# A gated attention block with an expert layer: scores in four row strips, 25 of 36 weight units split in the second phase, and values and gates in four buffers

## What was changed

The two score rounds now each take one half of the heads in four row strips of 32 rows, which write four PSUM banks (two of them are halves of the banks of the transposes). 25 of the 36 weight units move to the second phase, where eight buffers are loaded from its start and ScalarE and VectorE split one unit a step from its first step on. V, the gates G and the keys KZ have four buffers (V and KZ lie in the space of weights that come later), and ScalarE takes V and G out of PSUM earlier in its step. ScalarE copies the last quarter of the scores ahead of the normalization of the next tile. The state product of every other tile stands at the beginning of the value product's step, one step later than before. The spare rows are written in the first phase, and the first 12 output tiles between the shared tiles.

```diff
-UP, DOWN = 0, 2 * (E + 1)
+UP, DOWN = 0, 2
+N1 = 11
+NW = NU - N1
...
-            G = s1("G", [P, 2, D])
+            G = s1("G", [P, 4, D])
...
-            bT = ps("bT", [P, 2 * KC, P], F32, c1)
+            bTQ = ps("bTQ", [P, 2, 2 * KC, P], F32, c1)
+            bT, bQT = bTQ[:, 0], bTQ[:, 1]
...
+            bX = bTQ[:, :, :, :].rearrange("p b k n -> p (b k) n")[:, KC:3 * KC, :]
...
+            def strip_scores(r, j, a):
+
+                return bS[j][:, 2 * r + a, :] if j < 2 else bX[:, 2 * (j - 2) + a, :]
...
-                return Idx(s - FIRST) if 0 <= s - FIRST < NU else None
+                return Idx(s - FIRST) if 0 <= s - FIRST < N1 else None
...
# ScalarE, first phase: V ahead of the scores' copies, G ahead of the value product's
+                    w = tile_of(ROT)
+                    if w is not None:
+                        act.wait_ge(proj_vg, w.at(1, 1))
+                        wait(act, pvt, w.at(1, -3))
+                        nc.scalar.activation(V[:, w.slot(4), :, 0::3, :], heads_of(bVG[:, 0:D]), ACT.Copy,
+                                             scale=1.0 / WS).then_inc(v_done, 1)
...
+                    if w is not None:
+                        wait(act, rg_done, w.at(1, -3))
+                        nc.scalar.activation(G[:, w.slot(4), :], bVG[:, D:2 * D], ACT.Silu, scale=1.0 / WS
+                                             ).then_inc(g_done, 1)
...
# VectorE, first phase
-                    for a in range(2 - r):
-                        vec.tensor_tensor(sim[:, 8 * r + 4 * a:8 * r + 4 * a + 4, :], bS[a][:, :, :],
-                                          const("tri").unsqueeze(1).to_broadcast([P, 4, P]), ALU.mult
+                    tri = const("tri").unsqueeze(1)
+                    vec.tensor_tensor(sim[:, 8 * r:8 * r + 4, :].rearrange("p (b a) n -> p b a n", b=2),
+                                      bSS[:, :, 2 * r:2 * r + 2, :],
+                                      tri.unsqueeze(1).to_broadcast([P, 2, 2, P]), ALU.mult).then_inc(masked, 1)
+                    if r == 0:
+                        vec.tensor_tensor(sim[:, 4:8, :], bX, tri.to_broadcast([P, 4, P]), ALU.mult
                                           ).then_inc(masked, 1)
...
# TensorE, first phase
-                    for c in range(KC):
-                        for a, k_t in ((0, QT[:, KC + c, :]), (1, KO[:, c, :])):
-                            for j in range(2):
-                                q = slice(32 * (2 * r + j), 32 * (2 * r + j) + 32)
-                                z = mm(bS[j][:, 2 * c + a, :], k_t[q, :], QT[q, c, :], start=True, stop=True)
+                    for a, k_t in ((0, QT[:, KC + r, :]), (1, KO[:, r, :])):
+                        for j in range(4):
+                            q = slice(32 * j, 32 * j + 32)
+                            z = mm(strip_scores(r, j, a), k_t[q, :], QT[q, r, :], start=True, stop=True)
                     z.then_inc(scored, 1)
...
+                        wait(pe, copied, t.at(1, -2))
                         for k in range(KC):
                             nc.tensor.transpose(bT[:, k, :], xn[:, t.slot(2), P * k:P * k + P], const("ident"))
...
# second phase
-            STEPS = (-5, NP + 2)
+            WLOAD, WPREP = 13, 6
+            STEPS = (-6, NP + 2)
...
+                for v in range(RS):
+                    load_unit(Idx(v))
...
+                    v = expert_unit(at, WPREP)
+                    if v is not None:
+                        act.wait_ge(w2_in[v.slot(RS)], v.per(RS, 16, 16))
+                        nc.scalar.activation(WFH[:, bass.ds(v.at(1, N1), 1), :].rearrange("p o n -> p (o n)"),
+                                             stage2[:, v.slot(RS), :], ACT.Copy, scale=WS).then_inc(w2_hi, 1)
...
+                    v = expert_unit(at, WPREP)
+                    if v is not None:
+                        dve.wait_ge(w2_hi, v.at(1, 1))
+                        vec.scalar_tensor_tensor(out=row(WFL, v + N1), in0=stage2[:, v.slot(RS), :], scalar=WS,
+                                                 in1=row(WFH, v + N1), op0=ALU.mult, op1=ALU.subtract
+                                                 ).then_inc(w2_lo, 1)
...
+                            if j.c == 0 and j.i is None:
+                                pe.wait_ge(w2_lo, NW)
```

More of the change, by code:

```diff
@@ L161, in build @@
         gains = sb("gains", [P, 2])
+        spare_in = sem("spare_in")
         seen = sb("seen", [P, 2, NL], F16)
@@ L185, in build @@
             QR = s1("QR", [P, 2, D])
-            KZ = s1("KZ", [P, 2, 2 * (D + 32)])
+            KZ = WFH[:, N1:N1 + 9, :].rearrange("p u n -> p (u n)").bitcast(F32).rearrange("p (a n) -> p a n", a=4)
             QT = s1("QT", [P, 2 * KC, P])
@@ L189, in build @@
             sim = s1("sim", [P, H, P])
-            V = s1("V", [P, 2, H // 2, 4, HD])
+            V = WFH[:, N1 + 9:N1 + 17, :].rearrange("p u n -> p (u n)").bitcast(F32).rearrange(
+                "p (t g z e) -> p t g z e", t=4, z=4, e=HD)
             rT = s1("rT", [P, KC, P])
             sq = s1("sq", [P, D])
-            G = s1("G", [P, 2, D])
+            G = s1("G", [P, 4, D])
             y = s1("y", [P, 2, D])
@@ L214, in build @@
             vmean = s1("vmean", [P, KC, H])
-            bstage = [a[0:2, :, :].rearrange("p a n -> p (a n)") for a in (y, G)]
+            bstage = [a[0:2, 0:2, :].rearrange("p a n -> p (a n)") for a in (y, G)]
             wstage = sim[:, :, :].rearrange("p h n -> p (h n)")
             wstage2 = QKC[:, :]
-            bT = ps("bT", [P, 2 * KC, P], F32, c1)
+            bTQ = ps("bTQ", [P, 2, 2 * KC, P], F32, c1)
+            bT, bQT = bTQ[:, 0], bTQ[:, 1]
             bQK = ps("bQK", [P, 2 * D], F32, c1)
             bVG = ps("bVG", [P, 2 * D], F32, c1)
-            bQT = ps("bQT", [P, 2 * KC, P], F32, c1)
-            bS = [ps(f"bS{a}", [P, 4, P], F32, c1) for a in range(2)]
+            bSS = ps("bSS", [P, 2, 4, P], F32, c1)
+            bS = [bSS[:, a] for a in range(2)]
             bR = ps("bR", [P, 2 * D], F32, c1)
@@ L234, in build @@
             f_y = [bT[:, 0:KC, :].rearrange("p k n -> p (k n)"), bS[0][:, 0:KC, :].rearrange("p k n -> p (k n)")]
-            bSt = bQT[:, KC:2 * KC, :]
+            bSt = ret.rearrange("p (k n) -> p k n", k=KC)
+            bX = bTQ[:, :, :, :].rearrange("p b k n -> p (b k) n")[:, KC:3 * KC, :]
             consts_in, c16_in, gains_in, rot_in = sem("consts_in"), sem("c16_in"), sem("gains_in"), sem("rot_in")
@@ L312, in zero_slotted @@
                 at = (D + 16) * odd
-                return KZ[:, t.slot(2), at:at + D]
+                return KZ[:, t.slot(4), at:at + D]
             def keys(t):
-                return KZ[:, t.slot(2), :].rearrange("p (a x) -> p a x", a=2)[:, :, 0:D].rearrange(
+                return KZ[:, t.slot(4), :].rearrange("p (a x) -> p a x", a=2)[:, :, 0:D].rearrange(
                     "p a (g z) -> p g a z", z=2 * HD)[:, :, :, 0:HD]
-            def pair(r, k):
-                return 4 * (k // 2) + 2 * r + k % 2
+            def strip_scores(r, j, a):
+                return bS[j][:, 2 * r + a, :] if j < 2 else bX[:, 2 * (j - 2) + a, :]
             def drain(s, half):
@@ L332, in unit_of @@
                 if s is None:
-                    return tile_of(LN1) + -after
+                    return None
                 s -= after
-                return Idx(s - FIRST) if 0 <= s - FIRST < NU else None
+                return Idx(s - FIRST) if 0 <= s - FIRST < N1 else None
             def stat_step(tile_of, s):
@@ L364, in rotations, with spare_rows @@
                                  ).then_inc(rot_in, 16)
+                def spare_rows():
+                    sp.dma_start(by_expert[NL * CAP:NL * CAP + SPARE * P, :], pad_d[NL * P:PADS * P, :]
+                                 ).then_inc(spare_in, 16)
                 def step(tile_of, s):
@@ L383, in step @@
                                      ).then_inc(ctx_in[t.slot(2)], 16)
-                steps(sp, step, {FIRST + 1: constants, FIRST + 2: rotations})
+                steps(sp, step, {FIRST + 1: constants, FIRST + 2: rotations, 2: spare_rows})
             @block.gpsimd
@@ L428, in step @@
                         pool.wait_ge(w_hi, u.at(1, 1))
[L429 to L432, removed]
                         nc.gpsimd.tensor_tensor(WFL[:, bass.ds(u.at(1), 1), :].rearrange("p o n -> p (o n)"),
@@ L441, in step @@
                         wait(pool, qt, t.at(1, -1))
+                        c = tile_of(SCAT)
+                        if c is not None:
+                            pool.wait_ge(pos_done, c.at(1, 1))
+                            pool.wait_ge(xn2_done, c.at(1, 1))
                         nc.gpsimd.tensor_tensor(QR[:, t.slot(2), :], QKC[:, 0:D], swp[:, 0:D], ALU.add)
@@ L444, in step @@
                         if t.c % 2 == 0:
-                            wait(pool, stated, t.per(2, 1))
+                            wait(pool, stated, t.per(2, 1, -1))
```

(98 more changed lines are left out.)

## The program it belongs to

```python
def _L0_xattn_ref(query, key, value, W_Q, W_K, W_V, g_w, g_b, out_w, out_b):   # 16 heads of 16, L = 256, D = 256
    q = jnp.einsum('bld,hde->bhle', query, W_Q)
    k = jnp.einsum('bld,hde->bhle', key, W_K)
    v = jnp.einsum('bld,hde->bhle', value, W_V)
    q = _xpos(q, downscale=False)
    k = _xpos(k, downscale=True)
    sim = jnp.einsum('bhnd,bhsd->bhns', q, k) * _decay_mask(L, H)[None]
    ret = jnp.einsum('bhns,bhsd->bhnd', sim, v)
    mu = ret.mean(axis=-1, keepdims=True)
    var = ret.var(axis=-1, keepdims=True)
    ret = (ret - mu) / jnp.sqrt(var + GN_EPS)
    ret = ret.transpose(0, 2, 1, 3).reshape(B, L, D)
    gate = jax.nn.silu(query @ g_w.T + g_b)
    return ret * gate @ out_w.T + out_b

def _L0_ffn_ref(x, Wg, Wu, Wd, W1, W2):                                        # 8 experts, F = 512, top 2
    ...
    probs = jax.nn.softmax(xt @ Wg, axis=-1)
    topv, topi = jax.lax.top_k(probs, TOP_K)
    topv = topv / jnp.sum(topv, axis=-1, keepdims=True)
    cw = jnp.zeros((T, E), x.dtype).at[jnp.arange(T)[:, None], topi].set(topv)
    h = _gelu(jnp.einsum('td,edf->tef', xt, Wu))
    y = jnp.einsum('tef,efd->ted', h, Wd)
    moe = jnp.einsum('ted,te->td', y, cw)
    shared = _gelu(xt @ W1) @ W2
    return (shared + moe).reshape(B, S, D)

x = x + jnp.tanh(g_xattn[0]) * _L0_xattn_ref(_layernorm(x, axis=-1), ctx_1024, ctx_1024, ...)
x = x + jnp.tanh(g_ffn[0]) * _L0_ffn_ref(_layernorm(x, axis=-1), ...)
```

## The kernel as it stood

| | before |
|---|---|
| time, median of 3 | 723.55 us (723.5 to 723.71) |
| the profiled execution | 724.19 us, span 722.0 us |
| busy, share of the span | TensorE 92%, weight loads 74%, GpSimd 63%, VectorE 62%, ScalarE 56% |
| first phase, second phase | to about 408 us; from about 414 us |
| highest transfer rate of one fortieth of the span | 251 GB/s (the first one) |
| load of a weight unit | 256 KB, 36 of them |

### Its profile

The page is one execution under the profiler, slowest core; times in us unless marked ns, Lnnn a source line. Parts: engine busy times, 40 slices in busy tenths (PEclk is TensorE's granted clock), DMA queues, the critical chain, the costliest instruction groups (busy, mean ns, idle before and its releaser), DMA issues. The chain is left out here.

```text
span 722.0 us, 22104 instructions
## 1 busy us (share of the span) xinstructions
PE 662.2 (92%) x6969; PEld 533.1 (74%) x6970; DVE 445.7 (62%) x1556; ACT 402.7 (56%) x995; POOL 457.7 (63%) x392
## 2 busy tenths in 40 slices
PE   1788999999999999999899589999999999999994
PEld 1677878888787788887578579977777777777772
DVE  5556788888888888888667433444444444444441
ACT  4444565565455556455455244466666776666662
POOL 3468689999999999999885200015555555555554
PEclk9999999999999999999689889999999999999998
DMA  7121112212212221211101074249988889877774
GB/s 251 59 61 59 54 52 90 80 54 87 87 47 84 87 65 66 87 59 39 59 32 46 31 236 140 74 106 135 133 130 131 130 131 129 132 130 130 130 116 61
DMA packets 88461, 68.78 MB, mean 95 GB/s; under 512 B 48562, under 2 KB 80946, under 8 KB 87860
## 3 DMA queue, kind: packets, MB, share of 16 engines
q1 hardware_dynamic: 74100, 49.36, 26.6%
q0 software_dynamic: 14304, 18.69, 17.1%
HBM read 34.91 MB, written 26.83 MB: 86 GB/s over the span
## 5 line engine op out<-in xcount | busy, mean ns | idle before, releaser
L1168 POOL DMA_INDIRECT out<-yb,xg x78 | 121.7, 1560 | 187.8 <-ACT yb L1216 183.5
L1412 PE MATMUL yD<-WFH,hs 128*128 (+1 forms) x784 | 144.4, 273 | 2.4 <-issue 2.4
L406 POOL TENSOR_TENSOR pout<-pin,pexp 128x2 f32<-128x2 f32 x78 | 124.1, 1602 | 21.3 <-DVE pin L724 20.8
L1412 PE MATMUL yD<-WFL,hs 128*128 (+1 forms) x392 | 106.8, 273 | 0.0
L1380 PE MATMUL uA<-WFH,xgs 128*128 x312 | 105.5, 379 | 0.0
L1412 PEld LDWEIGHTS yD<-WFH,hs 128*128 128x128 f16 x784 | 76.7, 98 | 11.0 <-issue 3.2
L455 POOL DMA_INDIRECT rows_by_expert<-xn,posi x64 | 65.6, 1025 | 22.4 <-issue 14.9
L523 ACT ACTIVATE rT<-bR 128x256 f32<-128x256 f32 x32 | 12.3, 384 | 121.1 <-PE bR L969 94.2
L643 DVE TENSOR_TENSOR sim<-bS,c 128x512 f32<-128x512 f32 x96 | 63.3, 687 | 23.4 <-PE bR L969 14.6
L1278 DVE TENSOR_TENSOR hk<-g,hk 128x256 f16<-128x256 f32 x78 | 33.2, 425 | 67.0 <-ACT hk L1183 67.0
L1290 DVE TENSOR_TENSOR hs<-hT,hs 128x256 f16<-128x256 f32 x78 | 33.1, 425 | 66.4 <-ACT hs L1204 65.5
(11 more groups left out here) (181 smaller groups left out, 1749.7 us busy)
## 6 DMA issues: line engine op xcount, KB each, us to landing
xg<-rows_by_expert SPq DMA_DIRECT2D x78, 129.0 KB, 2.4
stage<-wf_in SPq DMA_DIRECT2D x36, 256.0 KB
X<-x_in SPq DMA_DIRECT2D x32, 128.0 KB, 2.9
ctxb<-ctx_in SPq DMA_DIRECT2D x32, 128.0 KB
out<-X SPq DMA_DIRECT2D x32, 128.0 KB, 1.8
rows_by_expert<-pad_in SPq DMA_DIRECT2D x16, 129.0 KB, 3.8
rows_by_expert<-pad_in SPq DMA_DIRECT2D x1, 1806.0 KB, 8.3
hs<-hk SPq DMA_TRANSPOSE x78, 3.5
```

Of the source, the lines that this page charges most:

```text
L406: nc.gpsimd.tensor_tensor(pout[:, m.slot(2), a:b], pin[:, m.slot(2), a:b], pexp[:, a:b], ALU.pow).then_inc(done, 1)
L1168: pool.indirect_dma_start(out_d[:, :], bass.IndirectOffsetOnAxis(ap=xg[:, j % RX, TK:TK + 1].bitcast(I32), axis=0), yb[:, j % RY, :], None ...
L1412: z = mm(yD[p.slot(2)][:, :], st, mo, start=k == 0 and q_ == 0, stop=k == FC - 1 and q_ == 2)
```

## Measured

The edit saved 3.1% of the run time.

The changed kernel takes 701.2 us (median of 4, 700.6 to 701.51) against 723.63 us for the kernel before (median of 4): ratio 0.9689, interval 0.9672 to 0.9706, faster by 3.1%.

The account below looks back on a forecast made before the run. TensorE was taken to bound the first phase, GpSimd and VectorE close behind. 723.5 us minus 24 for the steps plus 4 for the second phase's later start gave 703.5 us, 8 times in 10 between 689 and 717.

Parts of the forecast that it names:

- both terms of the sum: Whole kernel: 24 us saved over 32 first-phase steps, and about 4 us lost to the second phase's later first gelu.
- the prediction's slow side: If strips' weight loads do not overlap: scores save nothing, second phase costs up to 5 us, 728 us; slower 0.09.
- The scores: First phase: four row strips reaching the value product's rate save 1.1 us of TensorE's 2.2 us score time a step.
- The doubt whether weight loads of different row strips overlap: Score rounds: records 0.055 us apart fit two overlapping strips or a serial load equally; if serial, scores save nothing.
- The step: 0.75 us forecast: First phase: a step falls from about 10.6 to 9.85 us, less than TensorE's 1.1 us saving because VectorE limits next.
- the next limit: First phase: VectorE, keeping about 9.3 us of work a step, binds after TensorE and GpSimd are relieved.
- the term for the steps: First phase: 0.75 us saved a step over 32 steps, 24 us.
- The second phase: 4 us forecast: Phase join: six weight units of about 1 us load each make the first gelu some 4 us late, costing about 4.

## Looking back

### Why the prediction was right in its total, and where its terms were not

The kernel took 701.2 us where 703.5 was forecast. The total held by luck: both terms of the sum were too small, the gain by 5.7 us and the cost by 5.9, and the two errors nearly cancelled. The engine that was named as the bound was not the one.

**The main cause.** In the full first phase of the kernel before, GpSimd set the step: the profile shows no wait of it for another engine, and a step took 10.61 us. The change took a subtraction of 1.16 us a step from it. With only that work put back, and the scores left in four strips, the step was 10.61 us again, 20.1 of the 29.7 us that 31 steps of the first phase had gained were gone, and the kernel took 722.3 us, against 725.2 us for the kernel before on the same chip. The second bound lay just below: with GpSimd relieved but the score matmuls issued twice, so that a round took its old 1.1 us, the step was 10.17 us, TensorE was busy 98.49 of 100 us, and the kernel took 717.2 us (724.4 for the kernel before beside it). The changed kernel does both and takes 9.71 us a full step. With both put back it took 10.62 us. So in the full step taking the split off GpSimd is worth 0.45 us by itself, the four strips by themselves nothing, and both together 0.9 us. In the changed kernel TensorE is busy 96.31 of 100 us, and GpSimd waits for others only 2.5 us of 180; which of the two sets the step now no run shows.

**The bound: the wrong engine.** The prediction took TensorE for the bound because it was busy 96.4 of 100 us and GpSimd 94.08. The difference of the shares misled: GpSimd's other 6% were mostly the gaps in which it issues its indirect transfers (8.1 us of 180), not waits for anybody. From this the prediction's slow side was wrong too: if the strips saved nothing, relieving GpSimd was to bring little and the kernel to take 728 us. With GpSimd relieved and rounds of their old length it took 717.2.

**The scores: right in mechanism.** 1.1 us a step was forecast from four strips, and 0.9 came (a round from 1.11 to 0.66 us). The doubt whether weight loads of different row strips overlap is settled: the first matmuls of all four strips start within 0.02 us of each other, and the round is shorter. The Trainium skill ("TensorE: Matmul & The Clock Gate", section "Measured speedup vs the span model") gives four row strips of 512 columns 3.07 times the speed of one; the traces here agree in kind, with 1.7 times from two strips to four at 128 columns.

**The step: 0.75 us forecast, 0.96 measured.** VectorE was to be the next limit with some 9.3 us of work a step. It was not: 87.16 us of 100 at 9.71 us a step are 8.5 us. Part of its time before was small instructions stretched beside GpSimd. The groups of two of them, from 120 to 300 us (count, busy us, mean ns, idle before), in the kernel before, in the changed kernel, and with the subtraction back on GpSimd:

```profile
L707 DVE TENSOR_SCALAR hot<-c,ix 128x8 f16<-128x8 f32 x17 | 8.5, 500 | 0.0
L693 DVE TENSOR_TENSOR xn<-m 128x1 f32<-128x1 f32 x18 | 7.4, 414 | 0.0
```

```profile
L730 DVE TENSOR_SCALAR hot<-c,ix 128x8 f16<-128x8 f32 x19 | 4.7, 249 | 0.2
...
L716 DVE TENSOR_TENSOR xn<-m 128x1 f32<-128x1 f32 x19 | 2.7, 142 | 0.0
```

```profile
L732 DVE TENSOR_SCALAR hot<-c,ix 128x8 f16<-128x8 f32 x17 | 11.0, 649 | 0.0
L718 DVE TENSOR_TENSOR xn<-m 128x1 f32<-128x1 f32 x17 | 10.6, 626 | 0.0
```

They do the same work in 249 and 142 ns, and in 649 and 626 ns when GpSimd has its subtraction back. One of the second kind in the timeline of that last run, beside GpSimd's subtraction (start, duration):

```profile
259.41 1.16 POOL L446 TENSOR_TENSOR WFL<-stage,WFH 128x512 f16<-128x512 f32 x1
...
260.08 0.50 DVE L718 TENSOR_TENSOR xn<-m 128x1 f32<-128x1 f32 x1
```

It starts within GpSimd's subtraction and ends at 260.58, when that has ended (260.57). All 17 from 120 to 300 us do so, each ending 0.01 to 0.02 us behind it. The Trainium skill ("SBUF — State Buffer", section "SBUF: two separate sides") says that VectorE and GpSimd share a pair of ports, which VectorE needs for an instruction with two inputs in SBUF or in a two-port mode, and that the one that comes second waits for the other's whole instruction. These rows agree with it (this instruction reads two tiles in SBUF), though no run here isolated the port.

So the term for the steps, 24 us, measured 29.7 in 31 steps.

Not all of that is the full step. Of the 31 steps the first seven, while the pipeline fills, gave 7.6 us (72.30 to 64.66), the next 18 gave 15.0, and the last six 7.1. In the first seven the split stays on GpSimd in every kernel, and there the strips pay by themselves: with the score matmuls doubled these steps took 69.86 us, 5.2 of the 7.6 us. In the last six, 4.7 us go with the subtraction (61.89 us with it back, 57.22 without); in the rest of the difference TensorE's clock in the kernel before may have a part, at 0.50 of full speed from 350 to 365 us.

**A part that the sum did not have.** The early score copy on ScalarE was not priced. With ScalarE's order put back alone the kernel took 714.4 us, and the next tile's transposes, which now share a bank with scores, waited for that copy (10.8 us over 18 steps). That order moves the copies of V and G too, whose share is not shown.

**The second phase: 4 us forecast, 9.9 measured.** The step that failed is the place of the delay. Six units ahead of the first gelu were to make it late; it came 6.8 us after the phase's first matmul, as before (6.7). The delay came at the ninth unit: its load was issued behind sixteen zero-row transfers that take the issuing queue 11.9 us, ScalarE stood 6.16 us and TensorE 4.85, and the granted clock of the 11 us around it was 0.79. With the zero rows issued between the unit loads instead, the kernel took 695.3 us and the shared tiles, at the head of that phase, 6.9 us less. The other 3.0 us stay open.

### What to carry to other kernels

Rank two engines with nearly equal shares by what they wait for, not by the shares: here the one that waited for no other engine set the step, and the gaps of its own issuing counted as its work. When two bounds lie beside each other, put back each part of the change alone and both together: the four steps here (9.71 us, 10.61 and 10.17 with one part back, 10.62 with both) tell more than either run. Work moved to another phase brings its transfers into that phase's issuing queue: look at what already stands in it, since an engine that works in order passes the delay of one late load on to everything behind it.

### What the runs showed of the hardware that was not expected

The order of the score matmuls in the program did not matter. With strip 0's two matmuls first, then strip 1's, a round took 0.67 us as with the strips in turn (0.66), and the first matmuls of strips 2 and 3 have records ahead of strip 0's second one. The Trainium skill ("TensorE: Matmul & The Clock Gate", section "The mechanism") says that matmuls start and end strictly in program order; the records do not show the order in which the kernel was written, and whether the compiler changed it or TensorE did is open.

Issuing is not free for the issuing engine: sixteen transfers of 129 KB of zero rows took it 11.9 us, 0.74 us each, while eight loads of 256 KB took 3.97 us, 0.50 each.

With TensorE's wait of 4.85 us in the second phase the granted clock from 396 to 407 us was 0.79; with the zero rows issued between the unit loads the wait was gone, and it was 1.00. So part of those 11 us ran at the lower of the clock's two levels, 1.2 GHz, and none of them once TensorE no longer stood still.
